# Two Swin blocks and a whitening: another order of the beginning on all engines

### What is the reference?

```python
def swin_block_fn(x, shift, mask, ...):            # 8 heads of 8, windows of 7 x 7
    y = layer_norm(x, ln1_g, ln1_b)
    if shift: y = jnp.roll(y, (-shift, -shift), axis=(1, 2))
    wins = windows(y)                              # (256, 49, 64)
    q, k, v = split(wins @ qkv_w + qkv_b)
    attn = q @ k.T * hd ** -0.5 + bias_tab[REL_IDX] + mask
    out = softmax(attn) @ v
    x = x + unwindow(out @ proj_w + proj_b)
    z = gelu(layer_norm(x, ln2_g, ln2_b) @ fc1_w + fc1_b)
    return x + (z @ fc2_w + fc2_b)

x = swin_block_fn(x, 0, MASK0, ...)                # block 0
x = swin_block_fn(x, 3, MASK1, ...)                # block 1
x = iter_norm_whiten(x, gamma, beta)               # covariance in 4 groups of 16, 5 iterations
```

### What was edited?

Image pair 0 and block 0's bias rows are loaded first; pairs 3 to 6 and block 1's bias rows are issued after the first half's k and q. Pair 7 is transposed third, since its place is shared with a later buffer. TensorE makes the first half's k and q after two pairs, with block 0's folds and tables only. Pairs 7, 2 and 3 are transposed inside the start, pairs 4, 5 and 6 inside step 0, with fewer PSUM banks. Block 1's products for folds and tables come at the ends of steps 0 to 4, through the bank `bA` that the steps use; VectorE's part comes at the ends of steps 0 to 8. The second half's norm moves into the start of block 0, and the third half's variance into the start of both blocks. Several buffers move; one unused rounded copy is gone.

`offsets(k, ps)` is the old function without its projection part, which is now `offsets_proj`. `fold_proj`, `rounded`, `table_rows` and `table_turned` are the like parts of the old functions, with the same operations; `to_channels(i)` and `window_order(i)` now handle one pair, `XORDER[i]`. The diff, cut to its core:

```diff
-XGROUPS = ((0, 1), (1, 4), (4, PAIRS))
+
+XORDER = (0, 1, 7, 2, 3, 4, 5, 6)
...
+        TBANK = [PS[1], PS[2]] * 3 + [bA] * 4 + [bA, bO] * 3
...
+            load_x(XORDER[0])
+            load_bias(0)
+            for b in XORDER[1:4]:
+                load_x(b)
...
+                    if g1 == 0:
+                        for b in XORDER[4:]:
+                            load_x(b)
+                        load_bias(1)
...
+            act.dma_start(conb[:, lo:lo + n], con["all"][:, lo:lo + n]).then_inc(s_ident, 16)
+            act.dma_start(vecb[:, :, :].rearrange("p k v -> p (k v)"), par["vec"]).then_inc(s_par[0], 16)
+            act.dma_start(wraw[0], par["w"][0]).then_inc(s_par[0], 16)
             lo = CON_AT["centre"][0]
-            mid = CON_AT["avg64"][0] + CON_AT["avg64"][1]
             act.dma_start(conb[:, lo:mid], con["all"][:, lo:mid]).then_inc(s_stat, 16)
             act.dma_start(conb[:, mid:CON_COLS], con["all"][:, mid:CON_COLS]).then_inc(s_con, 16)
-            act.dma_start(vecb[:, :, :].rearrange("p k v -> p (k v)"), par["vec"]).then_inc(s_par, 16)
-            for k in range(2):
-                act.dma_start(wraw[k], par["w"][k]).then_inc(s_par, 16)
-            act.dma_start(sel_f, con["sel"]).then_inc(s_con, 16)
+            act.dma_start(sel_f, con["sel"]).then_inc(s_sel, 16)
+            act.dma_start(wraw[1], par["w"][1]).then_inc(s_par[1], 16)
...
                 evac_k(p, base, True)
                 evac_q(p, base, 0, base // 2 if base else None)
-                evac_v(base, 0, True)
                 if base:
+                    evac_v(base, 0, True)
                     square(base + 1)
                     act.wait_ge(mz_done, base)
                     variance(base + 1, 1)
+                else:
+                    variance(1, 1, True)
+                    act.wait_ge(s_zero, 3)
+                    evac_v(0, 0, True)
+                    for i in range(2, 5):
+                        window_order(i)
                 evac_k(p, base + 1, True)
+                square(base + 2)
                 evac_q(p, base + 1, 1, base // 2 + 1)
-                square(base + 2)
+                variance(base + 2, 0)
 
             window_order(0)
-            act.wait_ge(s_zero, 3)
             square(0)
+            act.wait_ge(s_zero, 2)
             variance(0, 0, True)
             window_order(1)
-            square(1)
-            variance(1, 1, True)
-            window_order(2)
-            act.wait_ge(s_tpcp, 2 * PAIRS)
-            act.wait_ge(s_prep, NPREP)
+            square(1, bO)
+            act.wait_ge(s_prep, NFOLD - 1)
...
+            def block_one(g):
+
+                if g == 0:
+                    fold_proj(0)
+                    dve.wait_ge(s_par[1], 16 * NPAR[1])
+                    widen(1)
+                elif g == 1:
+                    fold_weights(1, bA)
+                elif g == 2:
+                    fold_proj(1)
+                elif g == 3:
+                    table_rows(1, bA)
+                elif g == 4:
+                    table_turned(1, bA)
+                elif g < 9:
+                    table(1, g - 5)
+
+            dve.wait_ge(s_par[0], 16 * NPAR[0])
             dve.wait_ge(s_zero, 1)
             widen(0)
-            widen(1)
+            fold_weights(0, PS[0])
+            rounded()
             anorm(0, 0, first=True)
-            dve.wait_ge(s_wide, 2)
-            fold_weights(0)
-            fold_weights(1)
-            anorm(1, 1, first=True)
-            table_copies(0)
-            table_copies(1)
+            table_rows(0, PS[0])
+            table_turned(0, PS[3])
             table(0, 0)
             nc.vector.memset(lt[:, 0:1], 0.0).then_inc(s_btab, 1)
             start(0)
...
+                    if blk == 0 and g:
+                        block_one_used(g - 1)
                     f_v(p, nb)
                     scores(p, blk, nb, G + 1, 0, lambda i: (exp_done, 4 * G + 1 + i))
...
+                if first and blk == 0:
+                    pe.wait_ge(v_done, 4)
+                    pe.wait_ge(q_done, 2)
+                    for i in range(5, PAIRS):
+                        to_channels(i)
...
+                        if blk == 0 and first:
+                            pe.wait_ge(s_tpcp, 2 * PAIRS)
+                    f_k(p, G + 2, u)
+                    pe.wait_ge(*((var_used, G + 4) if ahead > 2 else (rx_done, G + 1)))
+                    f_q(p, u)
...
+                if blk == 0 and g < 5:
+                    pe.wait_ge(k_done, G + 3)
+                    block_one(g)
 
             def start(blk):
 
                 base, p = HALVES * blk, P[blk]
-                pe.wait_ge(k_done, base + 1)
-                f_v(p, 0)
                 if blk:
+                    pe.wait_ge(k_done, base + 1)
+                    f_v(p, 0)
                     f_xc(blk, base + 1)
                     pe.wait_ge(q_done, base + 1)
                     f_var(base + 1)
+                else:
+                    pe.wait_ge(q_done, 1)
+                    f_var(1)
+                    f_v(p, 0)
+                    to_channels(2)
+                    pe.wait_ge(s_round, 1)
+                    pe.wait_ge(s_tpcp, 6)
                 pe.wait_ge(s_btab, blk + 1)
                 if blk:
                     pe.wait_ge(gelu_done, 2 * base)
                 scores(p, blk, 0, base, 0)
+                pe.wait_ge(v_done, 2 * base + 2)
+                if blk == 0:
+                    to_channels(3)
                 scores(p, blk, 0, base, 1, lambda i: (max_done, 4 * base + 1 + i))
-                if blk:
-                    pe.wait_ge(var_used, base + 2)
-                pe.wait_ge(q_done, base + 1)
-                maxt(base)
-                pe.wait_ge(v_done, 2 * base + 2)
-                f_qk(p, base + 1, 1)
+                if blk == 0:
+                    to_channels(4)
+                    pe.wait_ge(s_tpcp, 10)
+                f_k(p, base + 1, 1)
                 if blk:
                     pe.wait_ge(relay_done, 2)
                 f_xc(blk, base + 2)
+                pe.wait_ge(var_used, base + 2)
+                pe.wait_ge(q_done, base + 1)
+                maxt(base)
+                if blk:
+                    pe.wait_ge(mres_done, base)
+                f_q(p, 1, bO)
+                pe.wait_ge(rx_done, base + 1)
+                f_var(base + 2)
...
+            def offsets_proj(k):
+                raw, v = wraw[k], P[k]["vec"]
+                pe.wait_ge(s_prep, NFOLD * k + 1)
                 for hh in range(2):
-                    last = mm(ps[:, CH * (1 + hh):CH * (2 + hh)], perm[hh][:, :], raw[:, 3 * CH:4 * CH])
-                last.then_inc(s_fold, 1)
-                pe.wait_ge(s_prep, 3 * k + 1)
+                    mm(bA[:, CH * hh:CH * (1 + hh)], perm[hh][:, :], raw[:, 3 * CH:4 * CH])
                 for w in range(2):
                     r = slice(CH * w, CH * w + CH)
-                    last = mm(PS[5 - 5 * k][r, 0:1], raw[r, 3 * CH:4 * CH], v[r, VB:VB + 1])
+                    last = mm(bA[r, 2 * CH:2 * CH + 1], raw[r, 3 * CH:4 * CH], v[r, VB:VB + 1])
                 last.then_inc(s_fold, 1)
 
-            pe.wait_ge(s_con, 16 * NCON)
-            offsets(0)
+            def table_rows(k, ps):
+                pe.wait_ge(s_bias[k], 16 * WS)
+                mm(ps[0:BIASR, 0:HEADS * NTOK], both[:, :], rawb[k][:, :]).then_inc(s_turn, 1)
+
+            def table_turned(k, ps):
+                mm(ps[0:BIASR, 0:HEADS * NTOK], turn[:, :], rawb[k][:, :]).then_inc(s_turn, 1)
+
+            def block_one(g):
+
+                if g == 0:
+                    offsets_proj(0)
+                elif g == 1:
+                    offsets(1, bA)
+                elif g == 2:
+                    offsets_proj(1)
+                elif g == 3:
+                    table_rows(1, bA)
+                else:
+                    table_turned(1, bA)
+
+            def block_one_used(g):
+
+                if g < 3:
+                    pe.wait_ge(s_prep, (NFOLD, NFOLD + 2, 2 * NFOLD)[g])
+                elif g < 5:
+                    pe.wait_ge(tab_link, 8 + g - 3)
+
+            pe.wait_ge(s_ident, 16)
+            to_channels(0)
+            offsets(0, PS[0])
+            pe.wait_ge(s_stat, 16)
+            pe.wait_ge(s_tpcp, 2)
+            f_xc(0, 0)
+            f_var(0)
             to_channels(1)
-            offsets(1)
-            pe.wait_ge(z_done, 1)
-            f_xc(0, 1)
-            f_var(1)
-            to_channels(2)
-
-            pe.wait_ge(s_bias, 16 * 2 * WS)
-            pe.wait_ge(s_prep, NPREP)
-            for k in range(2):
-                if k:
-                    pe.wait_ge(tab_link, 1)
-                mm(PS[0][0:BIASR, 0:HEADS * NTOK], both[:, :], rawb[k][:, :])
-                mm(PS[5][0:BIASR, 0:HEADS * NTOK], turn[:, :], rawb[k][:, :]).then_inc(s_turn, 1)
-
-            pe.wait_ge(s_round, 1)
-            pe.wait_ge(s_zero, 3)
-            pe.wait_ge(s_tpcp, 2 * PAIRS)
```

(171 more changed lines are left out.)

33 lines of the change are left out of this document (14 added, 19 removed).

### What does the profiler show before the change?

The page is one execution under the profiler, slowest core; times in us unless marked ns, Lnnn a source line. Parts: engine busy times, 40 slices in busy tenths (PEclk is TensorE's granted clock), DMA queues, the critical chain, the costliest instruction groups (busy, mean ns, idle before and its releaser), DMA issues. The chain is left out here.

```text
span 780.8 us, 27044 instructions
## 1 busy us (share of the span) xinstructions
PE 693.6 (89%) x11574; PEld 414.3 (53%) x11574; DVE 534.0 (68%) x919; ACT 357.8 (46%) x628; POOL 205.0 (26%) x505
## 2 busy tenths in 40 slices
PE   3766999899999998899768999999999987999778
PEld 2633556556666655343334566666566553434557
DVE  1744797788888865787456898887798555782123
ACT  2512455445545544675434455455355444764200
POOL 4000022123222112346500231231122124797000
PEclk9866999999999999999978999999999998999859
DMA  9200121112112111000000121121121110000004
GB/s 228 46 21 21 36 65 55 54 57 68 59 58 69 56 58 38 23 1 1 21 21 25 57 74 54 58 75 52 53 68 61 58 39 23 2 1 1 2 21 144
DMA packets 47627, 37.56 MB, mean 48 GB/s; under 512 B 28564, under 2 KB 47124, under 8 KB 47508
## 3 DMA queue, kind: packets, MB, share of 16 engines
q1 hardware_dynamic: 46496, 33.96, 14.9%
q10 hardware_dynamic: 1012, 1.87, 0.8%
HBM read 18.15 MB, written 4.01 MB: 28 GB/s over the span
## 5 line engine op out<-in xcount | busy, mean ns | idle before, releaser
L423 POOL TENSOR_TENSOR att<-osb,rec 128x392 f32<-128x392 f32 x64 | 71.1, 1111 | 365.5 <-DMA rec<-dens 365.5
L812 DVE TENSOR_REDUCE nmax<-psum 113x16 f32<-113x784 f32 x128 | 117.6, 959 | 42.7 <-PE psum L1024 42.5
L532 ACT ACTIVATE pt<-psum 113x784 f32<-113x784 f32 x128 | 98.6, 824 | 90.5 <-PE psum L1024 90.5
L1024 PE MATMUL psum<-bt,rows_r 117*113 117x392 f32 x256 | 79.0, 409 | 3.9 <-DVE nmax L812 1.2
L838 DVE RECIPROCAL rpk<-dpk 64x49 f32<-64x49 f32 x64 | 28.9, 452 | 53.6 <-DMA dpk<-osb 53.1
L1024 PE MATMUL psum<-pt,vbd 113*32 113x49 f32 x4096 | 59.8, 209 | 3.8 <-ACT osb L539 3.6
L491 ACT ACTIVATE lv<-psum,epsc 128x392 f32<-128x392 f32 x32 | 18.8, 588 | 96.8 <-PE psum L1024 95.6
L416 POOL TENSOR_TENSOR xl<-XW,xh 128x392 fp32r<-128x392 f32 x24 | 31.9, 1329 | 108.3 <-ACT xh L499 108.3
L1024 PE MATMUL psum<-kexp,qsb 32*49 32x196 f32 x2048 | 59.8, 341 | 0.5 <-DMA kexp<-ksb 0.5
L1024 PEld LDWEIGHTS psum<-pt,vbd 113*32 113x32 f32 x4096 | 50.7, 110 | 15.6 <-issue 14.5
L383 POOL TENSOR_TENSOR XW<-XW,wcol 128x49 f32<-128x49 f32 (+5 forms) x200 | 55.3, 314 | 11.8 <-DVE XW L911 11.6
(11 more groups left out here) (174 smaller groups left out, 1221.9 us busy)
## 6 DMA issues: line engine op xcount, KB each, us to landing
rec<-dens SPq DMA_DIRECT2D x64, 196.0 KB
kexp<-ksb SPq DMA_DIRECT2D x128, 49.0 KB
qexp<-qsb SPq DMA_DIRECT2D x128, 49.0 KB
XW<-x_dram SPq DMA_DIRECT2D x14, 196.0 KB, 4.6
out_dram<-XW SPq DMA_DIRECT2D x14, 196.0 KB, 2.4
dpk<-osb SPq DMA_DIRECT2D x64, 12.2 KB
dens<-rpk SPq DMA_DIRECT2D x64, 12.2 KB, 2.6
pt<-w_dram ACTq DMA_DIRECT2D x2, 384.0 KB, 7.6
```

The source lines that it names most:

```text
L423: nc.gpsimd.tensor_tensor(att[:, 4 * part:4 * part + 4, :], osb[part][:, :].rearrange("p (a n) -> p a n", a=4), rec[part][:, :].rearrange( ...
L532: nc.scalar.activation(pt[grp][:, b:b + 2, :], SC[0:KROWS, b:b + 2, 0:BANK], ACT.Exp)\
L812: nc.vector.tensor_reduce(nmax[:, b:b + 2, grp, :], SC[0:KROWS, b:b + 2, 0:BANK].rearrange("p a (k m) -> p a k m", m=NTOK), AX.X, ALU.max, ...
L1024: return nc.tensor.matmul(o, a, b, start=start, stop=stop, **k)
```

### What were the times without the change?

| | before |
|---|---|
| median of 3 runs (783.24 to 788.45) | 783.52 us |
| profiled execution, its own time | 782.55 us |
| its span | 780.8 us |
| PE busy | 693.6 us (89%) |
| PE weight loads (beside PE) | 414.3 us (53%) |
| VectorE (DVE) busy | 534.0 us (68%) |
| ScalarE (ACT) busy | 357.8 us (46%) |
| GpSimd (POOL) busy | 205.0 us (26%) |

### Faster or slower?

New time over old: 0.9897, so faster.

| | before | after |
|---|---|---|
| median | 783.46 us (783.24 to 788.45, 4 runs) | 774.04 us (771.01 to 778.94, 4 runs) |
| profiled execution, its span | 780.8 us | 773.1 us |
| PE / VectorE busy | 693.6 / 534.0 us | 696.2 / 529.9 us |

The ratio is 0.9897, 95% interval 0.9849 to 0.9944: 1.0% faster (9.4 us, or 1.2%, by the medians). The engines do nearly the same work; it stands elsewhere. In the experiments, medians and ratios leave out slow executions, those over 1.5% above the fastest of their kernel (five of the 19 of the kernel before, one of the ten with block 1's setup first).

The account below looks back on a forecast made before the run. TensorE was taken to bound the steady state (busy 19.80 of 20 us), a chain the beginning. Terms 24 - 8 - 1 - 5 + 1 = 11 us saved gave 772.5 us, range 764 to 780.

Parts of the forecast that it names:

- First k product 24 us earlier: Start of the kernel: first k/q product, at 45.66 before, starts when the first half's norm is ready near 22, 24 us earlier.
- the 8 to 11 supposed: Start of the kernel: the first transposes stay near 8 to 11 us, so the first half's norm is ready near 22.
- 8 us given back before the second k product: Three image pairs inside the start and the second half's norm cost 8 us; second half's k product near 44, 16 earlier.
- The last three pairs, 1 us allowed: Last three image pairs, about 5 us, fall mostly into the 5.83 us hole before 75.44; 1 us allowed as cost.
- 5 us given back in the halves: Halves 0 to 4, PE nearly full: block 1's offsets, projection and table products cost 5 us, shared-bank VectorE stalls included.
- Block 1's start, 1 us gained: Block 1's start, variance one step earlier: gains about 1 us, because its row maximum still waits for scores.
- The sum of 11 us: Whole kernel: total predicted gain, 24 - 8 - 1 - 5 + 1 = 11 us.
- The strongest way to the other side: VectorE's block-1 folds and tables delay nine steps over 1 us each, serial transposes cost 15 us, not 8; time 786 us.

### Why was the prediction right?

The main cause of the 9.4 us (783.46 to 774.04) is shown: the first k product waited for work that it did not need. In the kernel before it started 21.9 us after its norm was done. VectorE's spread of the row maxima, one event a half, stood 17.6 us ahead at half 1 in the changed kernel. With block 1's setup put back ahead of the first k product this lead was 4.5 us and the kernel took 781.02 us; with all images put back there it was 11.5 us and 781.71 us, against 773.46 us for the changed kernel on that chip. So both parts carry the gain. The intervals of these three times' ratios to the kernel before overlap; the leads in the traces do not.

- First k product 24 us earlier: measured 45.66 to 21.66, 24.0 us. Putting block 1's setup back costs 13.1 us there (34.75), putting the images back 10.3 us (31.92). These prices need not add up: 2.1 us of the 24.0 are the norm itself, which starts at 21.05 instead of 23.14 in all variants and was not undone by any. The first transposes came at 6.94 us, before the 8 to 11 supposed, but that is not what counts: in a second execution they came at 8.64, and the k product again at 21.66.
- 8 us given back before the second k product: 6.7 us (59.74 to 42.46), and 4.9 us in a second execution, where TensorE's clock stayed full for longer. The mechanism held: the first scores (31.91) followed the end of a pair's copies out of banks 1 and 2 (31.81), and PE and ScalarE alternated on one bank. With all images first, 2.5 of the 6.7 us remained; three pairs made the other 4.3. The rest goes, as far as the waits show, with the second half's norm in its new place between the row maxima: with the images first PE waited 3.70 us for it, and in the second execution of the changed kernel 1.67 us.
- The last three pairs, 1 us allowed: 0. They filled the hole; with the images first, a hole of 5.49 us came back.
- 5 us given back in the halves: this term was mis-sized, at 7.6 us measured. It counted the folds and the table products and left out that four finished tables move too, to halves 5 to 8. The folds and turns cost 3.2 us: halves 1 to 5 took 62.9 us with them and 59.7 without. The lead fell by only 0.5 us there, because the kernel before lost about 2.7 us at half 4 to a late gather (a wait of 4.42 us). Its own two tables in halves 1 and 2 are not the reason: from half 1 to 3 it took 30.65 us, against 30.16 with neither tables nor folds there. The four tables took 4.4 us between halves 5 and 10; with block 1's tables left out the lead stayed at 17.2 to 17.6 us and the kernel took 765.76 us. One table a half showed no clear cost where the kernel before makes its last two: from half 13 to 15 its two traces took 30.1 and 29.6 us, and kernels without tables there 29.2 to 30.8.
- Block 1's start, 1 us gained: 0.2 us (lead 12.7 at half 15, 12.9 at half 17). At half 16 the lead is 2.8 us smaller; in the program the transposed row maximum now follows the k product and the centring. By half 17 it is regained.

The sum of 11 us came out as 9.4; with the measured terms it is 24.0 - 6.7 - 0 - 7.6 + 0.2 = 9.9. That 11 lies close is in part luck: the 5 was 2.6 us too low and the 1 gained at block 1's start 0.8 too high, while the 8 and the 1 for the last pairs were 1.3 and 1.0 too high, the other way. By the first trace the lead is 24.0 - 6.7 - 0.5 - 4.4 + 0.2 = 12.6 us up to half 17, where the row spread stood 12.9 us ahead. After that, in code that both kernels share and that no term covers, this trace lost another 5.2 us and a second one 3.7. Late gathers of the denominators explain single drops. In the changed kernel VectorE waited 4.16 us for one, and its lead fell 1.8 us in that half:

```profile
460.62 0.46 DVE L865 RECIPROCAL rpk<-dpk 64x49 f32<-64x49 f32 x1 [4.16 <-DMA dpk<-osb]
461.00 1.78 DVE L839 TENSOR_REDUCE nmax<-psum 113x16 f32<-113x784 f32 x2
461.11 0.50 SPq L319 DMA_DIRECT2D dens<-rpk  x1
461.96 0.17 PEld L1053 LDWEIGHTS psum<-bn,rows_r 53*113 53x113 f32 x2 [1.06 <-DVE nmax L839]
```

The kernel before at the same half waited 0.90 us:

```profile
470.86 0.46 DVE L838 RECIPROCAL rpk<-dpk 64x49 f32<-64x49 f32 x1 [0.90 <-DMA dpk<-osb]
```

It has such late gathers too, in other halves, as at half 4. Whether the changed kernel meets them more often stays open: a second trace of the kernel before lost 0.8 us from half 17 to 31 against its first, and the six of changed kernels and variants 1.4 to 6.3 us. The strongest way to the other side, VectorE too full for block 1's work in nine steps and transposes that cost 15 us, was real in kind at halves 5 to 8 and cost about 1 us a half there, but for four halves, not nine; and all that was given back before the second k product was 6.7 us, not 15.

### What carries over to other kernels?

List what the first product of the steady loop really needs, and move everything else behind it; price it twice, by the chain that it leaves and by the room of the engine that gets it. In a loop whose bottleneck engine is nearly full, a second engine with 1.7 us to spare in a half cannot take 2.3 us of work for free. Follow one event of each iteration through both traces: the lead by iteration shows where 17.6 us at half 1 turn into 7.7 us at the end. Then read the iterations of the kernel before by themselves too: one late wait in it looks like a gain of the change.

### What did the runs show of the hardware?

- The same program was granted different clocks in the same stretch: 0.50 (1.2 GHz) and 1.00 (2.4 GHz) from 35 to 40 us. Up to 30 us both executions had the full clock and like PE work; from 30 to 35 us, where the clock fell in one, PE was busy 2.6 and 2.4 of 5 us. It was worth 1.8 us at the second k product. The Trainium skill ("TensorE: Matmul & The Clock Gate", Part 1) says that the number of slow matmuls at a kernel's start varies between runs of one kernel. These two traces show the like at a later place: both started with the full clock and parted only after 30 us.
- A gather of 12.2 KB, mostly waited for under 2 us or not at all, was waited for about 4 us or more in single halves within the blocks, in other halves in each execution (4.42 us at half 4, 4.16 at half 20, 4.45 at half 9); such a half took some 1.5 to 3 us longer. At the end of each block every trace has one or more waits over 5 us.
- VectorE operations with two SBUF inputs often took 1.27 us instead of 0.57 where GpSimd ran at the same time (not always: in this trace others overlapped and kept 0.57). The timeline of the kernel before:

```profile
467.00 1.33 POOL L416 TENSOR_TENSOR xl<-XW,xh 128x392 fp32r<-128x392 f32 x1
...
467.49 1.27 DVE L796 SCALAR_TENSOR_TENSOR lt<-lt,lv 128x392 f32<-128x392 f32 x1
...
468.79 0.57 DVE L797 SCALAR_TENSOR_TENSOR ly<-lt,ly 128x392 f32<-128x392 f32 x1
```

The Trainium skill ("SBUF — State Buffer", section "SBUF: two separate sides") says that the two engines share one pair of ports, which one holds for a whole instruction while the other is blocked. The trace agrees in kind: GpSimd's operation, the first to start, ended by its own record at 468.33, and VectorE's 0.43 us behind it at 468.76. That, too, narrows the room VectorE has for deferred work.
